# A graph network's first layer: row scaling moved from ScalarE to VectorE, and twelve tiles fetched row by row instead of six

## The chip, the cores and the metric

The kernel runs on one core of one Trainium2 chip. The metric is the device time of one launch in microseconds (us), as the median of several runs.

## The reference

Two message-passing layers run one after the other over 6,250 nodes and 106,250 edges that are sorted by their receiving node (`dst`). The change lies in the first, an attention layer with 4 heads of 32 channels:

```python
    x = nodes @ W + b_lin
    sent = x[snd]
    recvd = x[rcv]
    feat = jnp.concatenate([sent, recvd], axis=1).reshape(-1, H, 2 * C)
    logits = jnp.sum(feat * alpha, axis=-1)
    logits = jax.nn.leaky_relu(logits, negative_slope=NEG_SLOPE)
    seg_max = jax.ops.segment_max(logits, rcv, num_segments=n)
    e = jnp.exp(logits - seg_max[rcv])
    denom = jax.ops.segment_sum(e, rcv, num_segments=n)
    att = e / denom[rcv]
    msgs = att[:, :, None] * sent.reshape(-1, H, C)
    out = jax.ops.segment_sum(msgs, rcv, num_segments=n)
```

Layer norm and a ReLU come ahead of it, and the second layer (an edge network with two matrix products for each edge, summed by receiver) follows on its result.

## The kernel before

The edges lie in 832 tiles of 128, one edge to a partition. Four tiles are a group, eight groups a round (32 tiles); the first and the last round have four groups, so there are 27 rounds, numbered 0 to 26. `CLOSE` is round 25, `LAST` is 26.

**Gathering.** After the projection, the table of projected rows (`table1`, 130 numbers each: 128 channels and two logits) lies in HBM. GpSimd (POOL) issues one indirect DMA for each tile, which gathers 128 rows into the ring `rows0` of 24 groups (line 439 of the profile's kernel); before it writes a group it waits until the group 24 earlier has been multiplied (`agg0`). Some tiles are left out there: 17 (`LINE_TILES`) are fetched by SyncE (SP), one DMA for each row, into `rows_x`; 6 (`ACT_TILES0`) by ScalarE (ACT) in the same way, into `rows_w`. The trace calls `rows_w` moments, as it lies at the same place as that buffer of layer two. ACT's tiles are the second tile of a round. `fetch` (L1093) issues 32 rows in each round, so that a tile takes four rounds; for each 16 rows it first loads 16 offsets into registers (L108), then issues 16 DMAs (L1104).

**A round on the engines.** ACT copies the round's gathered logits into columns (`keep_logits`, L1052 to L1059). TensorE (PE) turns them (`turn_logits`, L863), VectorE (DVE) finds the maximum of each receiver with scans (`scan_rows` at L593 to `full_maxima` at L619, with PE turning in between), and ACT takes the exponential of what is left (`exponentials`, L1073). PE turns these weights and ACT keeps them in `edge_w` (`keep_weights`, L1079). From there on the groups run: PE multiplies weights by a one-hot matrix (L903), in the first group also two small products of the shift between rounds (`spread_delta`, L883 and L885); ACT takes two factors of that shift (`factors`, L1084 and L1085), with which DVE rescales a column (`rescale`, L629). The rows themselves have to be scaled by their weights: **ACT does that in place, one operation for each tile and head** (`scale_group`, L1091, 128x32 numbers each), 8 a group. The last two heads stay unscaled. Then PE multiplies the scaled rows by the one-hot matrix (L909, semaphore `agg0`), and DVE makes the one-hot matrix of the group after next (`mask`, L634) and adds the product into the sums (`add`, L639); in the first 49 groups it also adds a bias (L727). In the first group of a round DVE prepares the next round's penalties from a small piece of the list of receivers, which ACT loads (`halo`, L1068).

**What sets the order.** Every engine's order is written out by hand. ACT's is: exponentials, weights, then for each group its scalings, with the factors after the first group and the halo after the fourth, then the fetch, then the next round's copies of the logits. A DMA is issued by the engine's own instruction stream, in its place in that order. DVE's loop over the groups of a round calls `sum_group` (L642), and after the last one the scans of the next round. In rounds 25 and 26 the end of the layer is woven in (shares, sums, mixes).

The semaphores that matter: `ew_ready` (weights kept), `scaled0` (rows scaled), `oh0` (one-hot made), `agg0` (product of a group done), `acc0` (added), `spread` and `factor_done` (shift and its factors).

Of the kernel before, what the change touches and what calls it, by code (L numbers as in the profile page):

```python
# [7 lines left out]
P = 128  # L8
# [5 lines left out]
HC = CH // HEADS  # L14
SH = 2
# [7 lines left out]
TG = 4  # L23
GE = TG * P
RG = 8
HALF = RG // 2
# [28 lines left out]
PROJ_SLOTS = 3  # L55
LINE_SLOTS = 3
ACT_BATCH = 16
ACT_TURNS = 4
ACT_ROUND = P // ACT_TURNS
ACT_TILES0 = [SPANS[r][0] * TG + 1 for r in range(ACT_TURNS + 2, TURNS, ACT_TURNS)]  # L60
SHORT = E // P
# [24 lines left out]
def gnn_layers(nc, a, out, table1, table2, table3):  # L86
# [6 lines left out]
    with ctx:  # L93
# [22 lines left out]
        def sem(name):  # L116
            return ctx.enter_context(nc.semaphore(name))
# [34 lines left out]
        with ExitStack() as st:  # L152
# [99 lines left out]
            def converted(r):  # L252
# [8 lines left out]
             top_ready, w_ready, w_turned, ew_ready, factor_done) = (  # L261
                sem(n) for n in ("pen_ready", "pen_turned", "lg_kept", "lg_turned", "seg_ready", "ends_turned", "rows_ready", "carry_turned",
                                 "delta_ready", "spread", "shift_ready", "top_ready", "w_ready", "w_turned", "ew_ready", "factor_done"))
            oh0, scaled0, agg0, acc0 = (sem(n) for n in ("oh0", "scaled0", "agg0", "acc0"))
            half_in = [sem(f"half_in{s}") for s in range(RING // HALF)]
            line_in = [sem(f"line_in{s}") for s in range(LINE_SLOTS)]
            lines_in, offsets_ready = sem("lines_in"), sem("offsets_ready")
# [64 lines left out]
            def groups(r):  # L332

                return range(SPANS[r][0], SPANS[r][0] + SPANS[r][1])
# [10 lines left out]
            def row_of(n):  # L345

                if n in LINE_TILES:
                    return rows_x[:, LINE_TILES.index(n) % LINE_SLOTS, :]
                if n in ACT_TILES0:
                    return rows_w[:, ACT_TILES0.index(n) % 2, :]  # L350
                return rows0[:, n % (RING * TG), :]

            def ring_parts(r):

                n, end = SPANS[r][0] * TG, (SPANS[r][0] + SPANS[r][1]) * TG
                cuts = sorted({n, end, *(x for x in range(n, end) if x % (RING * TG) == 0), *(x + d for x in LINE_TILES + ACT_TILES0 for d in (0, 1) if n <= x + d < end)})
                return list(zip(cuts, cuts[1:]))

            def parts_after(r):

# [131 lines left out]
            def first_vector(dve):  # L492
# [118 lines left out]
                def full_maxima(r):  # L611
                    n = lines(r)
                    dve.wait_ge(carry_turned, r + 1)
                    note(dve.scalar_tensor_tensor(with_prev[0:n, :], head_pen[0:n, :], bank[5][0:n, CARRY:CARRY + 1], seg_max[0:n, :], ALU.add, ALU.max))
                    settle()
                    note(dve.scalar_tensor_tensor(top0[0:n, :], tail_pen[0:n, :], bank[5][0:n, CARRY + 1:CARRY + 2], with_prev[0:n, :], ALU.add, ALU.max))
                    settle()
                    dve.tensor_tensor(shifted[0:n, :], bank[4][0:n, 0:P], top0[0:n, :], ALU.subtract).then_inc(shift_ready, 1)
                    dve.tensor_tensor(weights[0:n, 1, :], top0[0:n, :], ends[0:n, :], ALU.mult).then_inc(top_ready, 1)  # L619
# [6 lines left out]
                def rescale(r, at):  # L626

                    dve.wait_ge(factor_done, 2 * (r + 1))
                    note(dve.tensor_scalar(acc[:, ds(at[0], 1)], acc[:, ds(at[0], 1)], factor[:, 0:1], None, ALU.mult))  # L629
                    note(dve.tensor_scalar(acc_w[:, ds(at[0], 1)], acc_w[:, ds(at[0], 1)], factor_w[:, 0:1], None, ALU.mult))  # L630
                    settle()
# [7 lines left out]
                    dve.tensor_tensor(acc2[:, :, ds(v, P)], acc2[:, :, ds(v, P)], both_sums[n // TG % 2][:, :, n % TG * P:(n % TG + 1) * P],  # L639
                                      ALU.add).then_inc(acc0, 1)  # L640

                def sum_group(g, at):  # L642
                    dve.wait_ge(agg0, g + 1)
                    for t in range(TG):
                        if g + 2 < GROUPS:
                            mask((g + 2) * TG + t)
                        add(g * TG + t, at[t])
# [22 lines left out]
                at = first_of(0)  # L670
                dve.wait_ge(zero_done, 2 * ZERO_PARTS + 1)
                dve.wait_ge(own_in, UNITS_A)
                rescale(0, at)
                linked = [0]

# [44 lines left out]
                for r in range(1, LAST):  # L720
                    span = groups(r - 1)
                    for k, g in enumerate(span):
                        if k and k % HALF == 0:
                            at = first_of(g)
                        sum_group(g, at[k % HALF * TG:(k % HALF + 1) * TG])
                        if g < NB:
                            dve.tensor_tensor(x_rows[:, g, :], x_rows[:, g, :], bias_all[:, :], ALU.add).then_inc(biased, 1)  # L727
                        if k == 0:
                            penalties(r)
                        if k == 2:  # L730
                            keep_row_penalties(r)
                    at = first_of(groups(r)[0])
                    scan_rows(r)
                    scan_row_ends(r)
                    full_maxima(r)
                    dve.wait_ge(acc0, (span[-1] + 1) * TG)
                    rescale(r, at)
                dve.wait_ge(biased, NB)
# [68 lines left out]
            def first_tensor(pe):  # L807
# [87 lines left out]
                def sum_group(r, g):  # L895
                    k = g - SPANS[r][0]
                    if k == 0:
                        pe.wait_ge(ew_ready, 2 * (r + 1))
                    pe.wait_ge(oh0, (g + 1) * TG)
                    if g >= 2:  # L900
                        pe.wait_ge(acc0, (g - 1) * TG)
                    for t in range(TG):
                        pe.matmul(stat_sums[g % 2][t * Q4:t * Q4 + LCOL, t * P:(t + 1) * P], edge_w[:, r % 2, k * TG + t, :], onehot[:, g % 2, t, :],  # L903
                                  start=True, stop=True)
                    if k == 0:
                        spread_delta(r)
                    pe.wait_ge(scaled0, (g + 1) * TG * SH)
                    for t in range(TG):
                        last = pe.matmul(row_sums[g % 2][:, t * P:(t + 1) * P], row_of(g * TG + t)[:, 0:CH], onehot[:, g % 2, t, :], start=True, stop=True)  # L909
                    last.then_inc(agg0, 1)  # L910
# [70 lines left out]
            def first_scalar(act):  # L981
# [100 lines left out]
                def factors(r):  # L1082
                    act.wait_ge(spread, r + 1)
                    act.activation(factor[:, :], bank[4][:, P:P + 1], ACT.Exp).then_inc(factor_done, 1)  # L1084
                    act.activation(factor_w[:, :], bank[4][:, P + 1:P + 2], ACT.Exp).then_inc(factor_done, 1)  # L1085
# [4 lines left out]
                            row = row_of(g * TG + t)[:, h * HC:(h + 1) * HC]  # L1090
                            act.activation(row, row, ACT.Copy, scale=edge_w[:, r % 2, (g - SPANS[r][0]) * TG + t, h:h + 1]).then_inc(scaled0, 1)  # L1091

                def fetch(r):  # L1093
                    j, k = divmod(r - 1, ACT_TURNS)
                    if r < 1 or j >= len(ACT_TILES0):
                        return
                    if r == 1:
                        act.wait_ge(offsets_ready, 1)
                        act.wait_ge(table_out, 16 * UNITS_A)
                    if k == 0 and j >= 2:  # L1100
                        act.wait_ge(agg0, ACT_TILES0[j - 2] // TG + 1)
                    for o in range(k * ACT_ROUND, (k + 1) * ACT_ROUND, ACT_BATCH):
                        for q, v in enumerate(offsets_of(act, "line0_", offsets, ACT_LINE + j, o, ACT_BATCH)):
                            act.dma_start(octets(rows_w[o + q:o + q + 1, j % 2, :]), row_at(act, bytes1, v, ROW1)).then_inc(act_row_in[j % 2], 16)  # L1104

                keep_logits(0)
                for r in range(TURNS):
                    exponentials(r)
                    keep_weights(r)
                    act.wait_ge(ew_ready, 2 * (r + 1))  # L1110
                    for k, g in enumerate(groups(r)):
                        scale_group(r, g)
                        if k == 0:
                            factors(r)
                            if r == 0:
                                halo(2)
                            if r == LAST:
                                shares_up(0)
                        if k == HALF - 1 and r + 3 < TURNS:
                            halo(r + 3)  # L1120
                        if r == CLOSE and k == parts_after(LAST)[0]:
                            keep_logits(r + 1)
                    fetch(r)
                    if r < CLOSE:
                        keep_logits(r + 1)
                shares_up(1)


# [529 lines left out]
```

## Time and profile before

| | |
|---|---|
| median of 3 runs | 2113.41 us (2111.79 to 2113.5) |
| the profiled execution's own time | 2109.4 us |
| its span in the profile | 2107.6 us |
| busy in the span | POOL 1556.6 us, PE 1527.5, DVE 1461.7, ACT 932.1 |
| first layer's gathers on POOL | from 63.1 to 1014.4 us, 759 of them |
| mean granted PE clock | 0.799 of full speed |

Times in the rows are microseconds from the start of the span. In a timeline a row has its start, its duration, the engine, the line, the operation and its tiles, how many in a row, and in brackets how long the engine had been idle and what ended that. "issue" is time in which the engine waited for nothing that the profile shows. Register, branch, semaphore and DMA-issuing instructions are not counted as busy; an engine's stream of DMA issues is shown as ACTq for ACT. A mean over the layer hides that its rounds have different limits, so the rows are taken round by round.

### The profile page before, as it was taken

To read this page: it belongs to the slowest core of one execution; us is meant where nothing else is said; L and a number is where in the kernel's file an instruction comes from. 1 tells how busy PE (TensorE), PEld (TensorE's weight loads), DVE (VectorE), ACT (ScalarE), POOL (GpSimd) and SP (SyncE) were. 2 spreads that over 40 slices of the span, in tenths; PEclk is the share of its full clock that TensorE was granted. 3 is DMA by queue.
4 is the path that set the end of the run, shared out by engine and by line. 5 is a ranking of instruction groups with operands and counts; after the bars stand their busy time and mean duration, and the time that the engine had idled before them with its cause. 6 is when DMAs were issued, how large, how long until landed. Compare 5 with 4: busy or idle time off the path is not lost.

```text
span 2107.6 us, 44463 instructions
## 1 busy us (share of the span) xinstructions
PE 1527.5 (72%) x8785; PEld 1060.3 (50%) x8785; DVE 1461.7 (69%) x5237; ACT 932.1 (44%) x2832; POOL 1556.6 (74%) x1656
## 2 busy tenths in 40 slices
PE   6566666555455454554648989998889888998898
PEld 5444454444243343343546655655555555555556
DVE  8677686766566566565877877767677677777677
ACT  8535344343352352342466544444444344444443
POOL 7777777777777777777377777777777777777774
PEclk9756665766666566666769999989999999999999
DMA  7222222222222222222063554455554455455553
GB/s 204 54 57 58 57 57 58 57 58 57 57 58 57 57 57 57 57 57 55 25 187 103 145 146 127 134 145 145 145 142 125 139 145 133 131 141 145 146 158 113
DMA packets 113031, 213.29 MB, mean 101 GB/s; under 512 B 36223, under 2 KB 76580, under 8 KB 102773
## 3 DMA queue, kind: packets, MB, share of 16 engines
q0 software_dynamic: 51616, 106.59, 20.5%
q1 hardware_dynamic: 54921, 101.96, 16.9%
q10 hardware_dynamic: 6220, 1.91, 0.5%
q14 instruction: 202, 1.65, 0.3%
q8 instruction: 72, 1.18, 0.2%
HBM read 197.43 MB, written 12.88 MB: 100 GB/s over the span
## 4 chain that ended last, share of the span: by engine, by line
SPq 25%; PE 20%; POOL 20%; issue 14%; DVE 12%; DMA 4%; ACT 3%; DVEq 1%; ACTq 0%; POOLq 0%
POOL rows L439 19%; SPq L1250 18%; SPq L108 5%; DVE acc L639 5%; PE pair L1348 4%; PE pair L1354 3%; PE pair L909 3%; PE bank L1363 3%; PE bank L1374 3%; DMA ea<-in_ea_t 2%; DVE onehot L634 1%; DMA rows<-table,index 1%; PE pair L903 1%; SPq L1246 1%; ACT feat L1405 1%
## 5 line engine op out<-in xcount | busy, mean ns | idle before, releaser
L1297 POOL DMA_INDIRECT acc<-table,index x806 | 763.3, 947 | 253.3 <-issue 240.4
L439 POOL DMA_INDIRECT rows<-table,index x759 | 720.9, 950 | 231.6 <-issue 226.4
L1091 ACT ACTIVATE rows<-rows,edge_w 128x32 f32<-128x32 f32 x1618 | 349.4, 314 | 1.3 <-issue 0.4
L639 DVE TENSOR_TENSOR acc<-acc,pair 128x256 f32 x832 | 348.6, 419 | 1.5 <-issue 1.4
L1560 DVE TENSOR_TENSOR acc<-acc,bank 128x128 f32 x832 | 239.3, 288 | 155.0 <-issue 40.4
L909 PE MATMUL pair<-onehot,rows 128*128 128x128 f32 x1618 | 335.2, 369 | 0.5 <-ACT rows L1091 0.5
L909 PEld LDWEIGHTS pair<-onehot,rows 128*128 128x128 f32 x1618 | 287.7, 266 | 55.8 <-ACT rows L1091 28.9
L1348 PE MATMUL pair<-ea,we 64*128 64x512 f32 x416 | 245.8, 673 | 91.1 <-DMA ea<-in_ea_t 91.1
L1433 ACT ACTIVATE hidden<-pair,be 128x512 f32<-128x512 f32 x208 | 142.9, 687 | 378.3 <-issue 173.8
L634 DVE TENSOR_SCALAR onehot<-iota_row,dst_rel 128x128 f32<-128x128 f32 x832 | 254.9, 307 | 75.5 <-PE pair L909 48.7
L1363 PEld LDWEIGHTS bank<-wn1b,ef 128*128 128x128 f32 x1664 | 235.9, 205 | 110.0 <-issue 110.0
L1354 PE MATMUL pair<-hidden,we 128*128 128x512 f32 x416 | 252.1, 690 | 1.4 <-ACT hidden L1433 1.4
L1363 PE MATMUL bank<-wn1b,ef 128*128 128x128 f32 x1664 | 235.6, 288 | 0.0
L1374 PE MATMUL bank<-onehot,msg 128*128 128x128 f32 x1664 | 227.9, 282 | 3.3 <-DVE x_rows L1580 3.3
L1523 DVE SCALAR_TENSOR_TENSOR ef<-pair,be,gate 128x512 f32<-128x512 f32 x208 | 154.6, 743 | 94.2 <-PE pair L1354 91.1
L1374 PEld LDWEIGHTS bank<-onehot,msg 128*128 128x128 f32 x1664 | 211.7, 199 | 3.8 <-issue 3.8
L1446 ACT ACTIVATE msg<-pre 128x512 f32<-128x512 f32 x208 | 130.1, 626 | 147.7 <-DVE pre L1542 123.1
L903 PE MATMUL pair<-onehot,edge_w 128*5 128x128 f32 x1664 | 111.4, 353 | 105.7 <-DVE acc L639 92.7
L1516 DVE TENSOR_SCALAR onehot<-iota_row,dst_rel 128x128 f32<-128x128 f32 x832 | 187.0, 301 | 0.1
L1440 ACT ACTIVATE gate<-ts,bt,wt 128x512 f32<-128x512 f32 x208 | 167.2, 804 | 27.2 <-DMA ts<-in_ts 25.9
L1059 ACT COPY lg_cols<-rows 128x8 f32<-128x8 f32 (+8 forms) x58 | 13.1, 238 | 373.5 <-DMA rows<-table,index 282.8
L1354 PEld LDWEIGHTS pair<-hidden,we 128*128 128x128 f32 x416 | 65.4, 198 | 168.9 <-issue 133.9
(171 smaller groups left out, 1346.4 us busy)
## 6 DMA issues: line engine op xcount, KB each, us to landing
ts<-in_ts SPq DMA_DIRECT2D x52, 1024.0 KB
rows_x<-table SPq DMA_DIRECT2D x2176, 0.5 KB
rows_y<-table SPq DMA_DIRECT2D x2048, 0.5 KB
ea<-in_ea_t SPq DMA_DIRECT2D x52, 512.0 KB, 5.5
rows_z<-table ACTq DMA_DIRECT2D x1024, 0.5 KB
acc<-table,index POOLq DMA_INDIRECT x806
moments<-table ACTq DMA_DIRECT2D x768, 0.5 KB
rows<-table,index POOLq DMA_INDIRECT x759
```

The source lines that it names most:

```text
L439: gp.indirect_dma_start(rows0[:, n % (RING * TG), :], None, table1, bass.IndirectOffsetOnAxis(index[:, n:n + 1], 0)).then_inc(half_in[g % ...
L634: dve.tensor_scalar(onehot[:, n // TG % 2, n % TG, :], iota_row[:, :], dst_rel[:, n:n + 1], None, ALU.is_equal).then_inc(oh0, 1)
L639: dve.tensor_tensor(acc2[:, :, ds(v, P)], acc2[:, :, ds(v, P)], both_sums[n // TG % 2][:, :, n % TG * P:(n % TG + 1) * P], ALU.add).then_i ...
L909: last = pe.matmul(row_sums[g % 2][:, t * P:(t + 1) * P], row_of(g * TG + t)[:, 0:CH], onehot[:, g % 2, t, :], start=True, stop=True)
L1091: act.activation(row, row, ACT.Copy, scale=edge_w[:, r % 2, (g - SPANS[r][0]) * TG + t, h:h + 1]).then_inc(scaled0, 1)
L1250: sp.dma_start(octets(rows_y[o + q:o + q + 1, j % LINE_SLOTS, :]), row_at(sp, bytes2, v, ROW2)).then_inc(line1_in[j % LINE_SLOTS], 16)
L1297: gp.indirect_dma_start(rows[:, g % RG1, t, :], None, table, bass.IndirectOffsetOnAxis(index[:, n:n + 1], 0)).then_inc(gathered[g % RG1], 16)
L1348: pe.matmul(bank[g % 2][:, :], we1[:, :], ea[:, g // HALF % 2, edges(g)], start=True, stop=True).then_inc(h1, 1)
L1354: pe.matmul(bank[2 + g % 2][:, :], we2[:, :], hidden[:, g % 2], start=True, stop=True).then_inc(h2, 1)
L1363: last = pe.matmul(bank[4 + g % 2][:, t * P:(t + 1) * P], ef[:, g % 2, t * P:(t + 1) * P], wn1b[:, :], start=True, stop=True)
L1374: last = pe.matmul(bank[6 + g % 2][:, t * P:(t + 1) * P], msg[:, g % 2, t, :], onehot[:, g % 2, t, :], start=True, stop=True)
L1560: dve.tensor_tensor(acc[:, ds(v, P)], acc[:, ds(v, P)], bank[6 + g % 2][:, t * P:(t + 1) * P], ALU.add).then_inc(acc1, 1)
```

## The change

VectorE scales the rows of rounds 0 to 24, with one operation for a group: the four tiles' first 64 channels, times the weights, each repeated over 32 channels (`scale_rows`). Where one of the group's tiles lies in another buffer, the group is cut there and takes two or three operations. The first two groups of a round are scaled after the scans (`open_scaling`), each further one two groups ahead, at the head of `sum_group`. PE waits for a new semaphore `scaled_v`. In rounds 25 and 26 ACT scales as before. ACT's fetch is now 64 rows a round for tiles of which each takes two rounds, 12 instead of 6 (`ACT_TURNS` 2); it comes in two halves of 32 around the halo, right after the factors, and starts in round 0. In the first half of an even round from 4 on it waits until the buffer's last user, the first group of that same round, has been multiplied.

```diff
-ACT_TURNS = 4
+ACT_TURNS = 2
 ACT_ROUND = P // ACT_TURNS
 ACT_TILES0 = [SPANS[r][0] * TG + 1 for r in range(ACT_TURNS + 2, TURNS, ACT_TURNS)]
...
+                def scale_rows(r, g):
+
+                    k = g * TG - SPANS[r][0] * TG
+                    for n, end in scale_parts(g):
+                        i = k + n - g * TG
+                        mine = rows_of(n, end)[:, :, 0:SH * HC].rearrange("p t (h c) -> p t h c", c=HC)
+                        dve.tensor_tensor(mine, mine, edge_w[:, r % 2, i:i + end - n, 0:SH].unsqueeze(3).broadcast_to([P, end - n, SH, HC]), ALU.mult).then_inc(scaled_v, 1)
+
+                def open_scaling(r):
+
+                    dve.wait_ge(ew_ready, 2 * (r + 1))
+                    for g in groups(r)[0:2]:
+                        scale_rows(r, g)
+
-                def sum_group(g, at):
+                def sum_group(g, at, r=None):
+                    if r is not None and g + 2 in groups(r):
+                        scale_rows(r, g + 2)
                     dve.wait_ge(agg0, g + 1)
...
                     full_maxima(r)
+                    if r < CLOSE:
+                        open_scaling(r)
                     dve.wait_ge(acc0, (span[-1] + 1) * TG)
                     rescale(r, at)
...
-                    pe.wait_ge(scaled0, (g + 1) * TG * SH)
+                    if r < CLOSE:
+                        pe.wait_ge(scaled_v, scaled_until(g))
+                    else:
+                        pe.wait_ge(scaled0, (g + 1 - SPANS[CLOSE][0]) * TG * SH)
...
-                def fetch(r):
-                    j, k = divmod(r - 1, ACT_TURNS)
-                    if r < 1 or j >= len(ACT_TILES0):
+                def fetch(r, half):
+                    j, k = divmod(r, ACT_TURNS)
+                    if j >= len(ACT_TILES0):
                         return
...
-                    if k == 0 and j >= 2:
+                    if k == 0 and half == 0 and j >= 2:
                         act.wait_ge(agg0, ACT_TILES0[j - 2] // TG + 1)
-                    for o in range(k * ACT_ROUND, (k + 1) * ACT_ROUND, ACT_BATCH):
+                    o0 = k * ACT_ROUND + half * ACT_ROUND // 2
+                    for o in range(o0, o0 + ACT_ROUND // 2, ACT_BATCH):
...
                 keep_logits(0)
-                for r in range(TURNS):
+                for r in range(CLOSE):
+                    exponentials(r)
+                    keep_weights(r)
+                    factors(r)
+                    fetch(r, 0)
+                    if r == 0:
+                        halo(2)
+                    if r + 3 < TURNS:
+                        halo(r + 3)
+                    fetch(r, 1)
+                    keep_logits(r + 1)
+                for r in (CLOSE, LAST):
                     exponentials(r)
                     keep_weights(r)
                     act.wait_ge(ew_ready, 2 * (r + 1))
```

How this moves the instructions is seen best on ACT, in round 4, from the scalings of its first group to the next round's copies. Before (L1084 and L1085 are the factors, L1068 the halo, L108 a load of 16 offsets, L1104 the issues of the fetch into `rows_w`, here moments, L1059 the first copy of round 5):

```order
L1091 ACTIVATE rows<-rows,edge_w 128x32 x7
L1084 ACTIVATE factor<-bank 128x1 [waits spread]
L1085 ACTIVATE factor_w<-bank 128x1
L1091 ACTIVATE rows_x<-rows_x,edge_w 128x32 x2
L1091 ACTIVATE rows<-rows,edge_w 128x32 x22
L1068 DMA dn<-in_dst_halo 66x130 [waits dn_used]
L1091 ACTIVATE rows<-rows,edge_w 128x32 x32
L108 TENSOR_LOAD offsets
L1104 DMA moments<-table 1x520 x16
L108 TENSOR_LOAD offsets
L1104 DMA moments<-table 1x520 x16
L1059 COPY lg_cols<-rows 128x2x4 [waits half_in2,half_in1]
```

The same place in the changed kernel (L1121 and L1122 are the factors, L1142 the fetch, L1105 the halo, L1096 the copy):

```order
L1121 ACTIVATE factor<-bank 128x1 [waits spread]
L1122 ACTIVATE factor_w<-bank 128x1
L108 TENSOR_LOAD offsets [waits agg0]
L1142 DMA moments<-table 1x520 x16
L108 TENSOR_LOAD offsets
L1142 DMA moments<-table 1x520 x16
L1105 DMA dn<-in_dst_halo 66x130 [waits dn_used]
L108 TENSOR_LOAD offsets
L1142 DMA moments<-table 1x520 x16
L108 TENSOR_LOAD offsets
L1142 DMA moments<-table 1x520 x16
L1096 COPY lg_cols<-rows 128x2x4 [waits half_in4,half_in3]
```

The scalings are gone, the fetch stands right behind the factors and has four batches of 16 rows instead of two, the first of them behind a wait for `agg0`, and the copies still stand behind all of it.

On DVE the place is the start of round 3, from the last two operations of the maxima to the first group's addition. Before (L629 and L630 rescale, L634 makes a one-hot matrix, L639 adds):

```order
L618 TENSOR_TENSOR shifted<-bank,blin_rep 66x128 [waits sc]
L619 TENSOR_TENSOR weights<-blin_rep,ends 66x128
L629 ISA [waits factor_done,acc0]
L629 TENSOR_SCALAR acc<-acc,factor 128x1
L630 ISA
L630 TENSOR_SCALAR acc<-acc,factor_w 128x1
L634 TENSOR_SCALAR onehot<-iota_row,dst_rel 128x128 [waits agg0,sc]
L639 TENSOR_TENSOR acc<-acc,pair 128x2x128 [waits acc0]
```

In the changed kernel (L663 is `scale_rows`, L644 and L645 rescale, L649 and L654 are the one-hot matrix and the addition):

```order
L633 TENSOR_TENSOR shifted<-bank,blin_rep 66x128 [waits sc]
L634 TENSOR_TENSOR weights<-blin_rep,ends 66x128
L663 TENSOR_TENSOR rows<-rows,edge_w 128x4x64 [waits ew_ready]
L663 TENSOR_TENSOR rows_x<-rows_x,edge_w 128x64
L663 TENSOR_TENSOR rows<-rows,edge_w 128x3x64
L644 ISA [waits factor_done,acc0]
L644 TENSOR_SCALAR acc<-acc,factor 128x1
L645 ISA
L645 TENSOR_SCALAR acc<-acc,factor_w 128x1
L663 TENSOR_TENSOR rows<-rows,edge_w 128x4x64 [waits sc]
L649 TENSOR_SCALAR onehot<-iota_row,dst_rel 128x128 [waits agg0]
L654 TENSOR_TENSOR acc<-acc,pair 128x2x128 [waits acc0]
```

Two groups are scaled between the maxima and the rescaling (the second in two pieces, as its first tile lies in `rows_x`), and the third ahead of the wait for the first product. In the five groups after that one such operation stands ahead of each wait for `agg0`.

## Rows read from the trace of the kernel before

**Rows 1.** The page: busy us, mean ns | idle us before, its releaser.

```profile
L439 POOL DMA_INDIRECT rows<-table,index x759 | 720.9, 950 | 231.6 <-issue 226.4
L1091 ACT ACTIVATE rows<-rows,edge_w 128x32 f32<-128x32 f32 x1618 | 349.4, 314 | 1.3 <-issue 0.4
```

**Rows 2.** The waits from 150 to 1040 us: us in total, times, longest.

```profile
ACT lg_cols L1059 <- DMA rows<-table,index: 282.8, 17, 19.2
...
ACT lg_cols L1059 <- issue: 79.3, 7, 11.6
...
POOL rows L439 <- PE pair L909: 5.2, 17, 0.3
```

**Rows 3.** ACT's timeline, 690 to 770 us, rounds 16 to 18.

```profile
690.44 0.20 ACT L1059 COPY lg_cols<-rows 128x8 f32<-128x8 f32 x1 [18.01 <-DMA rows<-table,index]
...
695.44 0.31 ACT L1073 ACTIVATE weights<-shifted 66x128 f32<-66x128 f32 x1 [4.52 <-DVE shifted L618]
...
699.27 0.17 ACT L1085 ACTIVATE factor_w<-bank 128x1 f32<-128x1 f32 x1
...
703.74 0.31 ACTq L1068 DMA_DIRECT2D dn<-in_dst_halo  x1
...
710.11 0.47 ACTq L1104 DMA_DIRECT2D moments<-table  x1
...
710.99 11.54 ACTq L1104 DMA_DIRECT2D moments<-table  x30
728.04 0.19 ACT L1059 COPY lg_cols<-rows 128x2 f32<-128x2 f32 x1 [16.75 <-DMA rows<-table,index]
...
747.98 0.47 ACTq L1104 DMA_DIRECT2D moments<-table  x1
...
748.86 11.25 ACTq L1104 DMA_DIRECT2D moments<-table  x30
```

**Rows 4.** ACT's timeline, 140 to 260 us, rounds 2 and 3.

```profile
155.58 0.31 ACT L1073 ACTIVATE weights<-shifted 66x128 f32<-66x128 f32 x1 [6.01 <-DVE shifted L618]
...
171.12 11.59 ACTq L1104 DMA_DIRECT2D moments<-table  x30
182.80 0.20 ACT L1059 COPY lg_cols<-rows 128x8 f32<-128x8 f32 x1 [11.38 <-issue]
...
189.75 0.31 ACT L1073 ACTIVATE weights<-shifted 66x128 f32<-66x128 f32 x1 [6.37 <-DVE shifted L618]
...
204.41 0.55 ACTq L1104 DMA_DIRECT2D moments<-table  x1
...
205.38 11.74 ACTq L1104 DMA_DIRECT2D moments<-table  x30
```

**Rows 5.** Line 108 on ACT: ns min/median/max, first and last start.

```profile
L108 ACTq TENSOR_LOAD <-offsets x112: 1217/1225/1474, 135.5 to 2004.7; - x112
```

**Rows 6.** TensorE's timeline, 690 to 770 us: round 16's first product.

```profile
699.10 2.08 PE L909 MATMUL pair<-onehot,rows 128*128 128x128 f32 x8
```

**Rows 7.** DVE's timeline, 159 to 230 us: a bias addition, its follower.

```profile
167.82 0.29 DVE L727 TENSOR_TENSOR x_rows<-x_rows,bias_all 128x128 f32<-128x128 f32 x1
168.02 0.28 DVE L634 TENSOR_SCALAR onehot<-iota_row,dst_rel 128x128 f32<-128x128 f32 x1
```

**Rows 8.** DVE's timeline, 1000 to 1062 us: an SBUF addition, its follower.

```profile
1048.55 0.41 DVE L718 TENSOR_TENSOR x_rows<-x_rows,rows 128x256 f32<-128x256 f32 x1
1048.88 0.41 DVE L639 TENSOR_TENSOR acc<-acc,pair 128x256 f32 x1
```

**Rows 9.** ACT's timeline at rounds 0 and 25.

```profile
99.47 0.31 ACT L1073 ACTIVATE weights<-shifted 34x128 f32<-34x128 f32 x1 [9.13 <-DVE shifted L618]
...
1000.59 0.20 ACT L1059 COPY lg_cols<-rows 128x8 f32<-128x8 f32 x1 [17.75 <-DMA rows<-table,index]
...
1005.58 0.31 ACT L1073 ACTIVATE weights<-shifted 66x128 f32<-66x128 f32 x1 [4.51 <-DVE shifted L618]
```

**Rows 10.** POOL's gathers, line 439: ns min/median/max, first and last start.

```profile
L439 POOL DMA_INDIRECT rows<-table,index x759: 940/944/2187, 63.1 to 1014.4; - x190
```

More of the change, by code:

```diff
@@ L263, in gnn_layers @@
                                  "delta_ready", "spread", "shift_ready", "top_ready", "w_ready", "w_turned", "ew_ready", "factor_done"))
-            oh0, scaled0, agg0, acc0 = (sem(n) for n in ("oh0", "scaled0", "agg0", "acc0"))
+            oh0, scaled0, scaled_v, agg0, acc0 = (sem(n) for n in ("oh0", "scaled0", "scaled_v", "agg0", "acc0"))
             half_in = [sem(f"half_in{s}") for s in range(RING // HALF)]
@@ L357, in ring_parts, with scale_parts, scaled_until, rows_of @@
                 return list(zip(cuts, cuts[1:]))
+            def scale_parts(g):
+                n, end = g * TG, (g + 1) * TG
+                cuts = sorted({n, end, *(x + d for x in LINE_TILES + ACT_TILES0 for d in (0, 1) if n <= x + d < end)})
+                return list(zip(cuts, cuts[1:]))
+            def scaled_until(g):
+                return sum(len(scale_parts(v)) for v in range(g + 1))
+            def rows_of(n, end):
+                if n in LINE_TILES or n in ACT_TILES0:
+                    return row_of(n).unsqueeze(1)
+                return rows0[:, n % (RING * TG):n % (RING * TG) + end - n, :]
             def parts_after(r):
@@ L672, in first_vector @@
                 dve.wait_ge(own_in, UNITS_A)
+                open_scaling(0)
                 rescale(0, at)
@@ L724, in first_vector @@
                             at = first_of(g)
-                        sum_group(g, at[k % HALF * TG:(k % HALF + 1) * TG])
+                        sum_group(g, at[k % HALF * TG:(k % HALF + 1) * TG], r - 1)
                         if g < NB:
@@ L1091, in scale_group @@
                             act.activation(row, row, ACT.Copy, scale=edge_w[:, r % 2, (g - SPANS[r][0]) * TG + t, h:h + 1]).then_inc(scaled0, 1)
-                def fetch(r):
-                    j, k = divmod(r - 1, ACT_TURNS)
-                    if r < 1 or j >= len(ACT_TILES0):
+                def fetch(r, half):
+                    j, k = divmod(r, ACT_TURNS)
+                    if j >= len(ACT_TILES0):
                         return
-                    if r == 1:
+                    if r == 0 and half == 0:
                         act.wait_ge(offsets_ready, 1)
                         act.wait_ge(table_out, 16 * UNITS_A)
-                    if k == 0 and j >= 2:
+                    if k == 0 and half == 0 and j >= 2:
                         act.wait_ge(agg0, ACT_TILES0[j - 2] // TG + 1)
-                    for o in range(k * ACT_ROUND, (k + 1) * ACT_ROUND, ACT_BATCH):
+                    o0 = k * ACT_ROUND + half * ACT_ROUND // 2
+                    for o in range(o0, o0 + ACT_ROUND // 2, ACT_BATCH):
                         for q, v in enumerate(offsets_of(act, "line0_", offsets, ACT_LINE + j, o, ACT_BATCH)):
@@ L1114, in first_scalar @@
                             factors(r)
-                            if r == 0:
-                                halo(2)
                             if r == LAST:
                                 shares_up(0)
-                        if k == HALF - 1 and r + 3 < TURNS:
-                            halo(r + 3)
                         if r == CLOSE and k == parts_after(LAST)[0]:
[L1122 to L1125, printed above, removed]
+                            keep_logits(LAST)
                 shares_up(1)
```

## The prediction

> **What bounds the kernel now.** I read the page first, then the waits of layer one, then ScalarE's (ACT's) timeline in two rounds. The page's costliest groups [rows 1] show POOL, which issues one indirect gather per tile: 720.9 us busy and 231.6 us idle for 759 gathers, so (720.9 + 231.6) / 759 = 1.255 us per tile, and its idle time is its own issue time. In the waits [rows 2] POOL waits 5.2 us for a free buffer in all of layer one, while ACT waits 282.8 us in 17 rounds for gathered rows. Layer one is therefore bound by POOL's pace for most of its length.
>
> It is not so everywhere. In the late round [rows 3] ACT's copies of the logits at 728.04 come after 16.75 us of idle time that a gather ended. In the early rounds [rows 4] the same copies at 182.80 come after "issue", not after a gather: rows had been gathered in advance, and the other engines set the pace. From the exponential at 155.58 to the next at 189.75 is 34.17 us. A round of 31 tiles at POOL's pace is 38.9 us. So the others have some 4.7 us of reserve in a round, and what the change adds to a round on ACT and VectorE (DVE) has to fit there.
>
> **What leaves POOL.** Six more tiles are fetched by ACT, all in rounds 4 to 24, ahead of the last gathers. That takes 6 x 1.255 = 7.5 us off POOL's last gather, which starts at 1014.4 [rows 10]. This is the gain if POOL stays the bound.
>
> **What leaves ACT, and what comes.** The scalings of 196 groups leave it, 8 each, 1,568 in all at 314 ns [rows 1]. They stood between the factors at 699.27 and the fetch at 710.11 [rows 3]; with the old 32 rows ACT was done at 722.53, 5.5 us before the rows that it waited for. The DMA issue takes ACT's instruction stream itself, and a copy behind it cannot start: in the early rounds the last issue ends and the copies follow 0.1 us later (171.12 + 11.59 = 182.71, then 182.80).
>
> Now one round of ACT, step by step, with 64 rows.
> - Exponential to the second factor: 699.27 - 695.44 = 3.83 us [rows 3]. That wait is for TensorE's delta products and stays. The next register load follows some 0.1 us later (estimate).
> - 32 rows: from the first issue at 710.11 to the last one's end at 710.99 + 11.54 = 722.53 is 12.42 us, with one of the two register loads inside. The other load is 1.225 us plus a gap of some 0.1 [rows 5]. That is 13.7 us, and it comes twice: 27.4 us. Over the rounds that I read, the 12.42 is between 12.13 (from 747.98 to 748.86 + 11.25 = 760.11) and 12.71 (from 204.41 to 205.38 + 11.74 = 217.12) [rows 3, 4], so one half takes 13.4 to 14.0 us.
> - The halo between the halves: 0.31 us [rows 3] and a gap, 0.4 us. Its wait on dn_used is for a cast that DVE makes in group 0, long past by then.
> - 0.1 us to the copies, and from the copies to the next exponential 695.44 - 690.44 = 5.0 us through TensorE's turn and DVE's scans [rows 3], all idle by then.
>
> Sum: 3.83 + 0.1 + 13.7 + 0.4 + 13.7 + 0.1 + 5.0 = 36.8 us, against 34.2 us before the change for everything together.
>
> **The added wait.** From round 4 on, in each even round, the first load waits for agg0 of that same round's first group, because the buffer of the tile fetched four rounds before is used there. That product ends at 699.10 + 2.08 = 701.18 [rows 6], 1.8 us after the stream would reach the load. Behind it on ACT are both halves of the fetch, the halo and the copies, and TensorE and DVE wait for the copies. So an even round is 38.6 us, in 10 rounds (4 to 22).
>
> **DVE.** It gets 234 scalings. The nearest row is an addition of 128x256 numbers in SBUF, 0.41 us, with the next operation starting 0.33 us after it [rows 8]; the bias addition of 128x128 likewise takes 0.29 us and costs 0.20 [rows 7]. I take 0.34 us; 0.20 and 0.41 are the ends. Of the eight groups of a round, two are scaled while DVE would wait for the factors, hidden behind TensorE's delta products, and the third while it would wait for the first product. Five stand on DVE's path: 5 x 0.34 = 1.7 us. The cuts at single tiles fall in the first two groups, so they are hidden with them. DVE's own round is 34.17 + 1.7 = 35.9 us with bias additions, and 34.17 - 8 x 0.20 + 1.7 = 34.3 us without. Both are below ACT's 36.8, so DVE costs nothing while ACT issues 64 rows; if ACT's cover went, it would cost 1.7 us a round. TensorE waits for the same counts of rows, scaled earlier than it reaches them; nothing is added there.
>
> **The sum.** The first exponential is at 99.47 [rows 9]. Round 0 takes 37.0 us (it has two halos, and its 64 rows now come in a round of four groups); rounds 1 to 3 take 3 x 36.8 = 110.4; rounds 4 to 23 take 10 x 38.6 + 10 x 36.8 = 754. That puts the exponential of round 24 at 1000.9. Round 24 fetches nothing and is DVE's: 34.3. The exponential of round 25 is then at 1035.2, where it was at 1005.58 [rows 9]: **29.6 us later**. Rounds 25 and 26 and all behind them keep their order. POOL's 7.5 us is given away: round 25's rows let ACT copy at 1000.59 before [rows 9], would be there at 993.1 now, and ACT asks at 1000.9 + 3.9 = 1004.8. POOL waits for no free buffer either. The tightest place is its first gather of round 4, 63 gathers after the first, at 63.1 + 63 x 1.255 = 142.2 [rows 10], which needs round 1's first product, at 99.47 + 37.0 + 5.7 = 142.2; later rounds leave more room.
>
> The profiled execution took 2109.4 us (span 2107.6), so 2139.0 now; the median of the runs shown is 4.0 us above it, so I say **2143 us**.
>
> The Trainium skill says in "DMA: Bandwidth & Descriptors", section "Issuing engines are not separate DMA queues", that issuing from several engines only saves the sequencer's time, which it calls usually small beside the transfer. By that rule the 32 more rows would cost ACT nothing, and the result would be the 7.5 us gained. The rows show that 32 issues take 12.4 us of ACT's stream, so it is the issuing that counts here. The same page, section "Latency and other measured facts", puts the floor of a register load at about 600 ns; with that figure a round would be about 2.5 us shorter, POOL would be the bound and the time 2106 us. This case's loads took at least 1217 ns.
>
> **The rivals.**
> - *POOL stays the bound, and the kernel is faster.* ACT's rounds would then have to average under 36.1 us: 0.8 us less for each of the 48 halves, 12.9 us instead of 13.7. For it: ACT's engine idles while it issues, and before it was scaling at the start. Against it: the second batch of 16 rows, issued with the scalings over, is as slow as the first, and the shortest half I found is 13.4. Time: 2113.4 - 7.5 = 2106 us. The middle case, no change, needs 13.1 us a half.
> - *The even rounds' wait costs nothing* (TensorE's first product comes before the stream gets to it): 10 x 1.8 us less, 2125 us. Against it: both hang on the same delta products.
> - *DVE becomes the bound.* If a scaling with its repeated factor costs over (36.8 - 34.2) / 5 = 0.53 us, DVE passes ACT in the odd rounds with bias additions. At 0.72 us four rounds (1, 2, 3 and 5) would be 1.0 us longer and round 24 by 1.9, some 6 us in all: 2149 us.
> - *Denser issuing is slower.* With every half as long as the longest, 14.0 us, 48 x 0.3 = 14 us come on top: 2157 us.
> - That the change does not do what it says is out: the order of the built kernel has the four batches and the scalings where the diff puts them.
>
> **How the numbers follow.** About 0.2% (4 us) is what a measurement of this kernel can tell from no change. I give the forecast 0.75, with 2130 to 2152 as its own range; denser issuing 0.07, DVE 0.06, the free even rounds 0.04, no change 0.03, POOL as the bound 0.05. The first four are slower, 0.92 together. The range reaches from the free even rounds to the densest issuing: 2124 to 2158 us.
>
> **What would show it.** Right: ACT's copies of the logits follow the last issue within 0.2 us in rounds 1 to 24 and never wait for a gather; exponentials 36.8 and 38.6 us apart by turns; POOL's last gather at about 1007; round 25's exponential near 1035. The forecast is wrong where ACT's copies still wait for gathers late in the layer, where a half takes under 13.1 us, or where DVE's scans start on DVE's own account in rounds that fetch.

## The result and the profile after

The median is now **2139.50 us** (2138.17 to 2142.71), against 2113.46 us (2111.79 to 2116.06) for the kernel before in the same comparison: a ratio of 1.0125, 95% interval 1.0112 to 1.0138. The kernel is 26.0 us slower.

The profiled execution took 2143.33 us (span 2141.5). The page and the waits of layer one answer to [rows 1, 2]. ScalarE (ACT) no longer waits for a gather at all. Between its copies of the logits its engine is idle, and what ended that was its own stream of DMA issues ("issue"):

```profile
L454 POOL DMA_INDIRECT rows<-table,index x753 | 727.1, 966 | 229.8 <-issue 223.7
...
L1096 ACT COPY lg_cols<-rows 128x2 f32<-128x2 f32 (+8 forms) x64 | 14.1, 233 | 685.7 <-issue 685.7
```

```profile
ACT lg_cols L1096 <- issue: 657.5, 23, 30.0
...
PE bank L897 <- ACT lg_cols L1096: 147.7, 23, 8.3
...
DVE fore L608 <- PE bank L897: 103.7, 23, 6.5
```

The second and third rows of the waits show who waits behind ACT: TensorE for the copies (147.7 us), and VectorE (DVE) with its first scan for TensorE (103.7 us).

ACT's timeline in the same stretch as [rows 3], from the middle of one round to the next but one:

```profile
700.30 0.31 ACT L1110 ACTIVATE weights<-shifted 66x128 f32<-66x128 f32 x1 [4.51 <-DVE shifted L633]
...
704.12 0.17 ACT L1122 ACTIVATE factor_w<-bank 128x1 f32<-128x1 f32 x1
707.38 12.21 ACTq L1142 DMA_DIRECT2D moments<-table  x32
719.63 0.31 ACTq L1105 DMA_DIRECT2D dn<-in_dst_halo  x1
721.38 12.44 ACTq L1142 DMA_DIRECT2D moments<-table  x32
733.92 0.20 ACT L1096 COPY lg_cols<-rows 128x8 f32<-128x8 f32 x1 [29.63 <-issue]
...
738.92 0.31 ACT L1110 ACTIVATE weights<-shifted 66x128 f32<-66x128 f32 x1 [4.51 <-DVE shifted L633]
...
742.75 0.17 ACT L1122 ACTIVATE factor_w<-bank 128x1 f32<-128x1 f32 x1
744.00 12.59 ACTq L1142 DMA_DIRECT2D moments<-table  x32
...
758.39 12.23 ACTq L1142 DMA_DIRECT2D moments<-table  x32
770.72 0.19 ACT L1096 COPY lg_cols<-rows 128x2 f32<-128x2 f32 x1 [27.81 <-issue]
...
775.98 0.31 ACT L1110 ACTIVATE weights<-shifted 66x128 f32<-66x128 f32 x1 [4.51 <-DVE shifted L633]
```

The first interval is an even round (738.92 - 700.30 = 38.62 us), the second an odd one (775.98 - 738.92 = 37.06). From the second factor to the first issue it is 3.26 us in the even one and 1.25 in the odd one: a wait of 2.0 us ahead of the register load. (The odd round shown loses 0.45 us of that again, in the issues of its two halves and in its copies.) The last issue ends at 721.38 + 12.44 = 733.82 and the copies start at 733.92.

DVE's timeline shows what a scaling costs it, and that it waits ahead of its scans (205.69 is the shortest of these waits in a round that fetches):

```profile
205.69 0.42 DVE L608 TENSOR_TENSOR_SCAN fore<-pen_f,bank 66x128 f32<-66x128 f32 x1 [2.63 <-PE bank L897]
...
734.99 0.42 DVE L608 TENSOR_TENSOR_SCAN fore<-pen_f,bank 66x128 f32<-66x128 f32 x1 [6.18 <-PE bank L897]
...
748.80 0.41 DVE L663 TENSOR_TENSOR rows<-rows,edge_w 128x256 f32<-128x256 f32 x1
749.13 0.27 DVE L649 TENSOR_SCALAR onehot<-iota_row,dst_rel 128x128 f32<-128x128 f32 x1
...
772.05 0.42 DVE L608 TENSOR_TENSOR_SCAN fore<-pen_f,bank 66x128 f32<-66x128 f32 x1 [4.00 <-PE bank L897]
```

POOL's gathers, which answer to [rows 10]:

```profile
L454 POOL DMA_INDIRECT rows<-table,index x753: 940/944/2187, 63.1 to 1018.8; - x189
```

There are six fewer of them, and yet the last one starts 4.4 us later than before, not 7.5 us earlier. The median of one is the same, 944 ns, but the mean went from 950 to 966 ns [rows 1]: some gathers became slower. The chain does not go through them here, so this costs nothing in this kernel, but it is a step that the prediction had wrong, and several experiments go to it.

The exponential of round 25 was at 1005.58 [rows 9]:

```profile
1002.22 0.31 ACT L1110 ACTIVATE weights<-shifted 66x128 f32<-66x128 f32 x1 [4.55 <-DVE shifted L633]
...
1036.26 0.31 ACT L1110 ACTIVATE weights<-shifted 66x128 f32<-66x128 f32 x1 [29.67 <-DVE shifted L633]
```

That is 30.7 us later. Two questions were left: whether ACT's stream is really what the time hangs on (and not DVE's new work, which came with it), and what slowed the gathers.

### The profile page after: what moved, and what is told of

Read it like the earlier page. It is cut to its first block, busy times and chain, and to the rows that moved or that the text cites. A ratio compares the mean times of both kernels' runs of the same rounds, so it can differ in the third digit from the quotient of the medians.

```text
span 2141.5 us, 44694 instructions
## 1 busy us (share of the span) xinstructions
PE 1545.8 (72%) x8785; PEld 1070.2 (50%) x8785; DVE 1532.4 (72%) x5471; ACT 597.8 (28%) x1276; POOL 1562.7 (73%) x1650
## 4 chain that ended last, share of the span: by engine, by line
SPq 28%; ACTq 26%; PE 15%; issue 14%; DVE 8%; ACT 3%; POOL 3%; DMA 2%; DVEq 0%; POOLq 0%
ACTq L1142 20%; SPq L1292 20%; SPq L108 6%; ACTq L108 5%; PE pair L1390 2%; POOL rows L445 2%; PE pair L1396 2%; DMA ea<-in_ea_t 2%; PE bank L1405 2%; PE bank L1416 1%; PE pair L946 1%; DVE acc L654 1%; PE bank L917 1%; PE bank L919 1%; SPq L1288 1%
## 5 line engine op out<-in xcount | busy, mean ns | idle before, releaser
L946 PE MATMUL pair<-onehot,rows 128*128 128x128 f32 x1606 | 352.4, 384 | 0.5 <-ACT rows L1128 0.5
L654 DVE TENSOR_TENSOR acc<-acc,pair 128x256 f32 x832 | 348.4, 419 | 1.1 <-issue 1.1
L946 PEld LDWEIGHTS pair<-onehot,rows 128*128 128x128 f32 x1606 | 301.9, 279 | 58.7 <-issue 36.1
L649 DVE TENSOR_SCALAR onehot<-iota_row,dst_rel 128x128 f32<-128x128 f32 x832 | 247.9, 299 | 33.6 <-PE pair L946 31.9
L1096 ACT COPY lg_cols<-rows 128x2 f32<-128x2 f32 (+8 forms) x64 | 14.1, 233 | 685.7 <-issue 685.7
L1558 DVE TENSOR_SCALAR onehot<-iota_row,dst_rel 128x128 f32<-128x128 f32 x832 | 188.3, 306 | 0.2
L1584 DVE TENSOR_TENSOR pre<-bank,acc 128x512 f32<-128x512 f32 x184 | 125.0, 679 | 17.6 <-PE bank L1405 16.2
```

Source lines behind the costliest of these rows:

```text
L649: dve.tensor_scalar(onehot[:, n // TG % 2, n % TG, :], iota_row[:, :], dst_rel[:, n:n + 1], None, ALU.is_equal).then_inc(oh0, 1)
```

## The experiments

Each is an edit of the changed kernel, if nothing else is said. Of the first four the kernel before took 2109.92 us (median of 15 runs), of the last four 2108.18 us (22 runs).

**32 rows a round, scaling on VectorE.** One part of the change alone.

```
-ACT_TURNS = 2
+ACT_TURNS = 4
```

> VectorE scales as in the change, but ScalarE fetches 32 single rows a round again (6 tiles). Theory (ScalarE's issuing of 64 rows sets the round): a round of ScalarE falls by one half, to 36.8 - 13.7 = 23.1 us, its copies wait for gathers again, POOL is the bound and the time is near that before. On the pace of POOL two theories differ. Scalings on VectorE slow the gathers (they run on top of one another): the pitch stays at the 1.271 us of the change, 759 x 0.016 = 12 us more, 2125 us. ScalarE's denser issuing slows them: the pitch is back at 1.255 us, 2113 us. Rival (VectorE's 234 scalings set the round, not the issuing): 2139 us stays.

Measured: 2123.11 us, a ratio of 1.0060 (1.0046 to 1.0074), 13.2 us over the kernel before. Its page and its waits:

```profile
L454 POOL DMA_INDIRECT rows<-table,index x759 | 736.4, 970 | 231.5 <-issue 226.0
```

```profile
ACT lg_cols L1096 <- DMA rows<-table,index: 488.4, 18, 31.7
```

ACT waits for gathers again (488.4 us in 18 rounds), so POOL is the bound, and the gathers are slow (970 ns) although ACT issues no more rows than before. The denser issuing is therefore not what slows them. Moving the scalings to DVE thus has a price of its own, 13 us where POOL is the bound; in the changed kernel it is hidden behind ACT's longer stream.

**The last 16 rows behind the copies.** The work of ACT stays; a quarter of the issuing goes to the place where ACT waits for the scans.

```
-                    o0 = k * ACT_ROUND + half * ACT_ROUND // 2
-                    for o in range(o0, o0 + ACT_ROUND // 2, ACT_BATCH):
+                    o0 = k * ACT_ROUND + (0, 2, 3)[half] * ACT_BATCH
+                    for o in range(o0, o0 + (2, 1, 1)[half] * ACT_BATCH, ACT_BATCH):
...
                     keep_logits(r + 1)
+                    fetch(r, 2)
```

> The last 16 of the 64 rows of a round are issued behind the copies of the logits, where ScalarE waits some 5 us for the next scans. Theory (the issuing ahead of the copies sets the round): 6.9 us leave the path and some 2 us come back where the batch outlasts that wait: rounds of about 32 and 34 us, so POOL is the bound. With the gathers at the 1.271 us of the change, 753 x 1.271 against 759 x 1.255, 4.6 us over the kernel before: 2118 us. With the gathers at 1.255: 2106 us. Rival (all that ScalarE issues counts wherever it stands, as it must be through before the next exponential): 2139 us stays.

Measured: 2113.34 us, 1.0015 (1.0006 to 1.0024), 3.4 us over the kernel before where 4.6 was expected with slow gathers. ACT's timeline:

```profile
695.16 0.20 ACT L1096 COPY lg_cols<-rows 128x8 f32<-128x8 f32 x1 [27.85 <-DMA rows<-table,index]
...
696.54 5.48 ACTq L1142 DMA_DIRECT2D moments<-table  x16
702.07 0.31 ACT L1110 ACTIVATE weights<-shifted 66x128 f32<-66x128 f32 x1 [6.42 <-issue]
...
721.41 5.37 ACTq L1142 DMA_DIRECT2D moments<-table  x16
733.27 0.19 ACT L1096 COPY lg_cols<-rows 128x2 f32<-128x2 f32 x1 [27.21 <-DMA rows<-table,index]
```

```profile
ACT lg_cols L1096 <- DMA rows<-table,index: 359.9, 14, 29.6
...
ACT lg_cols L1096 <- issue: 168.3, 8, 22.5
```

From the copies to the exponential it is 6.91 us now and not 5.0: the batch outlasts the scans by 1.9 us. In return the issuing ends at 721.41 + 5.37 = 726.78, and 6.5 us later a gather, not ACT's stream, lets the copies go; between 150 and 1040 us that is so in 14 rounds. The same 64 rows and the same scalings cost 26 us in one order and 3 in the other. So the order of ACT's stream sets the time of the changed kernel, and neither DVE's work nor the count of issues by itself does.

**The weights of the scalings from PSUM.** ACT copies the turned weights from PSUM to SBUF (edge_w), and the scalings read them there. Here they read the PSUM copy, which is turned into two free banks, 6 and 7.

```
+            def turned_weights(r, kind):
+                at, step = (0 if r < CLOSE else WCOL) + kind * SH * pitch(r), SH * pitch(r)
+                return bank[6 + r % 2 if r < CLOSE else 5][:, at:at + step]
...
-                        dve.tensor_tensor(mine, mine, edge_w[:, r % 2, i:i + end - n, 0:SH].unsqueeze(3)...
+                        by = turned_weights(r, 0).rearrange("p (h n) -> p n h", h=SH)[:, i:i + end - n, :]
+                        dve.tensor_tensor(mine, mine, by.unsqueeze(3)...
...
-                    pe.transpose(bank[5][:, WCOL:WCOL + n], weights[0:n, 0, :], ident[0:n, 0:n])
+                    pe.transpose(turned_weights(r, 0)[:, 0:n], weights[0:n, 0, :], ident[0:n, 0:n])
```

> VectorE takes the weights of the scalings from PSUM and not from SBUF, so that a scaling reads one operand from SBUF and not two; ScalarE's 64 rows stay. Theory for the time: the issuing is the bound, 2139 us (within 4). For POOL: if scalings slow the gathers through their two SBUF operands, the mean gather goes from 966 back to 950 ns and the last one starts at about 1007 us and not 1018.8; if ScalarE's issuing slows them, or any scaling does, they stay at 966 ns and 1019 us.

Measured in a single run: 2143.58 us, as long as the profiled execution of the changed kernel. The page, and the gathers and scalings by their lines:

```profile
L458 POOL DMA_INDIRECT rows<-table,index x753 | 718.6, 954 | 229.7 <-issue 226.1
```

```profile
L458 POOL DMA_INDIRECT rows<-table,index x753: 940/945/2182, 63.1 to 1010.2; - x189
```

```profile
L668 DVE TENSOR_TENSOR rows<-rows,bank x207: 220/414/446, 102.7 to 1023.3; 128x256 f32<-128x256 f32 x85, 128x192 f32<-128x192 f32 x8, 128x64 f32<-128x64 f32 x6, 128x128 f32<-128x128 f32 x5
```

The scalings are as many and as long (median 414 ns, before this edit 418), ACT's issuing is the same, and only the place of one operand changed. The gathers went from 966 to 954 ns, three quarters of the way back to 950, and the last one starts 8.6 us earlier. What slows them is thus for the most part the scalings' second operand in SBUF; the other kernels with scalings on DVE bear it out, with 965 to 970 ns where the weights are read from SBUF and 954 ns where they are read from PSUM. The Trainium skill says in "SBUF — State Buffer", section "Who interferes with whom", that a DVE instruction with two inputs in SBUF contends with a GpSimd instruction that reads SBUF, and these gathers read their index there; this pair of runs agrees. The remaining 4 ns stay unexplained.

**A third buffer for ACT's rows.** It takes away what the first load of an even round waits for. The tile's slot and its semaphore go by 3 in all places, as in these:

```
-                    if k == 0 and half == 0 and j >= 2:
-                        act.wait_ge(agg0, ACT_TILES0[j - 2] // TG + 1)
+                    if k == 0 and half == 0 and j >= 3:
+                        act.wait_ge(agg0, ACT_TILES0[j - 3] // TG + 1)
```

> A third buffer for ScalarE's rows, so that the first register load of an even round no longer waits for that round's first product. Theory (that wait is on the path): 10 even rounds at 36.8 us and not 38.7, 19 to 20 us less: 2120 us, the exponential of round 25 at 1016 to 1017 us. Rival (the wait only fills time that would be idle): 2139 us stays. If POOL is the bound before that is reached, the copies wait for gathers late in the layer.

Measured: 2118.51 us, 1.0047 (1.0030 to 1.0063). On this chip that is 8.6 us over the kernel before, 17 us less than the 26 of the change. ACT's timeline at round 25 and the waits:

```profile
1016.40 0.31 ACT L1110 ACTIVATE weights<-shifted 66x128 f32<-66x128 f32 x1 [10.13 <-DVE shifted L633]
```

```profile
ACT lg_cols L1096 <- issue: 637.8, 23, 28.0
...
ACT lg_cols L1096 <- DMA rows<-table,index: 19.0, 1, 19.0
```

The exponential of round 25 comes 19.9 us earlier than in the changed kernel, as worked out from 10 waits of 2.0 us. ACT's stream still sets 23 rounds; a gather is the last to arrive in one.

**Late batch and PSUM weights together.** The two edits above in one kernel.

> Both edits together: the last 16 rows behind the copies, and the weights of the scalings from PSUM. POOL is the bound by the late batch (as e2_late_batch showed) and its gathers are near their old pace by the PSUM weights (last gather 8.6 us earlier in e3_psum_weights, 1010.2 against 1018.8). Theory: some 4 us less than the kernel before (its last gather starts at 1014.4), 7 us less than the late batch alone. Rival (in a round that POOL bounds, the gathers slow down for another reason): no less than the late batch alone, 3 us over the kernel before.

Measured: 2104.61 us, 0.9983 (0.9974 to 0.9992), 3.6 us less than the kernel before. Its page says 954 ns for a gather, and its exponential of round 25 is at 1001.53, where it was at 1005.58:

```profile
L458 POOL DMA_INDIRECT rows<-table,index x753 | 718.6, 954 | 229.8 <-issue 225.8
```

```profile
1001.53 0.31 ACT L1115 ACTIVATE weights<-shifted 66x128 f32<-66x128 f32 x1 [4.50 <-DVE shifted L637]
```

So the 7.5 us that six tiles fewer were to give are there as soon as nothing stands in front of them, less what the gathers still lose: round 25 is 4.05 us earlier, and 753 gathers that take 4 ns longer cost 3.0 us.

**ScalarE scales and fetches 64 rows.** The kernel before with ACT_TURNS = 2: the other part of the change alone.

> The kernel before, with 64 rows a round and ScalarE still scaling: the scaling is not moved, the issuing is doubled. Theory (a half of 32 rows costs 13.7 us of ScalarE's stream, beside the scalings): a round is 34.2 + 13.7 = 47.9 us in some 23 rounds, 270 to 280 us more: 2380 to 2390 us. Rival (issuing overlaps the scalings): near 2140 us. For POOL: with no scaling on VectorE the mean gather is 950 ns although ScalarE issues as many rows as in the change; if issuing slows POOL it is 966 ns.

Measured in a single run: 2327.52 us, 219 us over the kernel before, 50 to 60 less than expected. The page and ACT's timeline:

```profile
L439 POOL DMA_INDIRECT rows<-table,index x753 | 715.3, 950 | 377.5 <-issue 221.5
```

```profile
719.45 0.31 ACT L1073 ACTIVATE weights<-shifted 66x128 f32<-66x128 f32 x1 [4.50 <-DVE shifted L618]
...
734.12 0.47 ACTq L1104 DMA_DIRECT2D moments<-table  x1
734.14 0.73 ACT L1091 ACTIVATE rows<-rows,edge_w 128x32 f32<-128x32 f32 x3
...
735.00 25.31 ACTq L1104 DMA_DIRECT2D moments<-table  x62
760.40 0.20 ACT L1059 COPY lg_cols<-rows 128x8 f32<-128x8 f32 x1 [25.11 <-issue]
...
765.49 0.31 ACT L1073 ACTIVATE weights<-shifted 66x128 f32<-66x128 f32 x1 [4.51 <-DVE shifted L618]
```

The gathers keep their 950 ns beside 64 issues a round. As a round takes 46 us here, these issues are less dense than in the change; together with the first experiment, where the gathers are slow beside 32 issues a round, it speaks against issuing as what slows them.

A round is 46.04 us and not 47.9. The added half cost what was expected: from the first issue to the end of the last it is 735.00 + 25.31 - 734.12 = 26.19 us, 13.8 more than the 12.42 of one half. From the exponential to the first issue it is 14.67 us, exactly as in the kernel before (710.11 - 695.44 [rows 3]). That issue starts at 734.12 while the last scalings still run, so ACT's stream had gone past them and made its register load meanwhile, in both kernels. What the expectation had wrong is the round to which it added the half: the early round of 34.17 us [rows 4] has 6.95 us from its copies to the next exponential, as ACT waits longer for DVE there, and here these are 5.09 us. Over 24 rounds the 1.9 us make up 45 us of the miss. The rest is in how the expectation summed up: round 0, which fetches nothing in this kernel, takes 22.6 us (exponentials at 99.50 and 122.11), and even 24 rounds of 47.9 us behind it come to 266 us more by round 25, not 270 to 280. With 24 rounds of 46.0 the sum is 122.1 + 24 x 46.0 = 1226; the exponential of round 25 is at 1225.61.

**Register loads of 32.** ACT_BATCH = 32: two loads a round and not four.

> The change with register loads for 32 rows and not 16: two loads a round and not four. If a load costs 1.22 us whatever its size, a round is 2 x 1.3 = 2.6 us shorter, 34.2 and 36.1 us by turns; POOL (1.271 us a gather) is then the bound late in the layer, and the time is 8 to 10 us over the late batch's at most, 2112 to 2122 us. If a load costs by the number of its registers, rounds stay at 36.8 and 38.7 us: 26 to 30 us over the kernel before, as in the change.

Measured: 2113.26 us, 1.0027 (1.0015 to 1.0039), 5.1 us over the kernel before. The time is where the first theory put it, but not for its reason. The loads by their line, in 150 to 1000 us, first of the changed kernel, then of this one:

```profile
L108 ACTq TENSOR_LOAD <-offsets x90: 1220/1328/1654, 154.2 to 990.2; - x90
```

```profile
L108 ACTq TENSOR_LOAD <-offsets x45: 2194/2285/2476, 152.3 to 953.3; - x45
```

A load of 32 takes 2285 ns against 2 x 1328 = 2656 for two of 16, so it does cost by its registers, with only some 0.4 us fixed. An odd round in ACT's timeline, and round 24:

```profile
716.99 0.31 ACT L1110 ACTIVATE weights<-shifted 66x128 f32<-66x128 f32 x1 [4.52 <-DVE shifted L633]
...
752.59 0.31 ACT L1110 ACTIVATE weights<-shifted 66x128 f32<-66x128 f32 x1 [4.51 <-DVE shifted L633]
...
972.10 0.31 ACT L1110 ACTIVATE weights<-shifted 66x128 f32<-66x128 f32 x1 [4.51 <-DVE shifted L633]
...
1011.45 0.31 ACT L1110 ACTIVATE weights<-shifted 66x128 f32<-66x128 f32 x1 [4.50 <-DVE shifted L633]
```

```profile
ACT lg_cols L1096 <- DMA rows<-table,index: 87.6, 4, 30.2
```

The odd round takes 35.60 us, where the one shown of the changed kernel took 37.06. Over the 24 rounds that fetch, the saving is 1.25 us a round, not 2.6: round 24's exponential, at 1002.22 in the changed kernel, is 30.1 us earlier, at 972.10. Two loads fewer account for 2 x (2656 - 2285) ns = 0.74 us of the 1.25; what gives the rest is not shown. Round 24 then takes 39.35 us, where it took 34.04: ACT waits for POOL's gathers in 4 rounds now, and so a part of the saving is lost again. The kernel became 21 us shorter.

**All three edits together** (late batch, PSUM weights, third buffer).

> Late batch, PSUM weights and third buffer together. POOL is the bound with or without the third buffer, so the same as late batch and PSUM weights alone within 0.2%, some 4 us less than the kernel before. Rival (the waits for a round's first product still hold back copies in some rounds): up to 4 us less again.

Measured: 2101.28 us, 0.9973 (0.9963 to 0.9982), 6.9 us less than the kernel before and, as the change is 26.0 us over it, some 33 us less than the change. This is the version to keep. Its exponential of round 25:

```profile
1001.02 0.31 ACT L1115 ACTIVATE weights<-shifted 66x128 f32<-66x128 f32 x1 [4.51 <-DVE shifted L637]
```

The median is 3.3 us under that of the two edits without the third buffer, yet the exponentials of round 25 are only 0.5 us apart (1001.02 and 1001.53). The two profiles have the rest of their difference behind that round (1097.5 and 1103.1 us to the end of the span), at which no edit is aimed. So whether the third buffer adds anything here stays open.

## Why the prediction held, and where it missed

- **What bounds the kernel after.** ACT's stream of issues, as forecast: the copies follow the last issue by 0.1 us and never wait for a gather. It was tested from two sides, with all of DVE's work in place: removing one wait (third buffer) gave back the 10 x 2.0 us that the arithmetic of the stream said, and moving 16 issues (late batch) shortened the stream so far that POOL became the bound.
- **The round of ACT.** Forecast 36.8 and 38.6 us by turns; the stretch shown has 37.06 and 38.62. Of the terms, 3.83 us to the second factor is 3.82 to 3.83, the 5.0 us behind the copies are 5.00 and 5.26, and a half with 32 rows has 12.2 to 12.6 us of issuing, as the 12.42 taken. Round 24, which fetches nothing, was forecast at 34.3 us and takes 1036.26 - 1002.22 = 34.04.
- **The wait of the even rounds.** Forecast 1.8 us in 10 rounds; the trace shows 2.0, and taking it away moved round 25 by 19.9 us. The rival in which it is free is out.
- **VectorE.** A scaling costs its stream 0.33 us (749.13 - 748.80), forecast 0.34, and in the rounds that fetch DVE waits 2.6 to 6.5 us ahead of its scans: hidden, so the rival "DVE becomes the bound" is out. Without ACT's cover the price shows: with 32 rows a round, rounds 1 to 5 take 175.7 us (exponentials at 123.11 and 298.84) and took 169.1 before (122.08 and 291.19), 1.3 us a round where 1.7 was forecast.
- **Denser issuing.** It is not slower for ACT: over the layer 32 issues take 12.1 to 12.8 us, about what they took in the kernel before (12.13 to 12.71 in the rounds read).
- **The pace of POOL: the step that failed.** The prediction priced the six tiles at 6 x 1.255 us and put the last gather at about 1007; it started at 1018.8. The step took the pace of the gathers as given, and did not ask what the scalings do to POOL when they come to DVE. They lengthen the mean gather by 16 ns, 753 x 16 = 12 us, as much as the miss, mainly through their second operand in SBUF. It cost nothing only because ACT's stream was longer; that the forecast of the time held in spite of it is luck, as nothing in the prediction weighed this slowing. In the rival "POOL stays the bound" it would have decided: the time there was given as 2106 us, 7.5 us faster, and the late batch, which makes that rival true, was 3.4 us slower than the kernel before.
- **The size.** Round 25's exponential was forecast 29.6 us late and came 30.7 late. The medians are 26.0 us apart: the execution profiled before stands 4.0 us under its median and the one profiled after 3.8 us over it, and the prediction carried only the first of these offsets over. What follows round 25's exponential took 1097.4 to 1105.6 us in the ten profiles (1102.0 before, 1105.2 after), though no edit is aimed at it, so executions scatter by as much as the 3.6 us missed. That this scatter is all of the miss is not shown.

## What to carry to other kernels

A DMA that an engine issues stands in that engine's stream with its full issue time (here 0.34 us a row and 1.3 us for a register load of 16); put it where the engine would wait anyway, and count each round's slack before more are added. When work moves from one engine to another, ask what its operands share with a third: here an elementwise operation with both operands in SBUF slowed another engine's gathers, and reading one of them from PSUM gave most of that back. A cost that is hidden today (POOL's 12 us) is the bound of the next version.

## What the runs showed of the hardware

- A gather that POOL issues takes longer when DVE runs operations with two SBUF operands beside it: 950 ns without the scalings, 965 to 970 ns with them, 954 ns with the same scalings reading one operand from PSUM. The number of DMAs that ACT issues a round did not slow it: 950 ns with 64 as with 32 without the scalings, 966 ns with 64 and 970 ns with 32 beside them.
- ACT's stream runs ahead of its own arithmetic: a register load and the first issue (734.12 us) went by while scalings, the last of them up to 735.3 us, were still running.
- A register load costs by its size: 1.33 us for 16 registers, 2.29 us for 32.
